# Three experts' weights split where they lie, four parked at half rate, and the router's last steps reordered

## The chip, the cores and the metric

One core of a Trainium2 chip runs the whole kernel. The metric is device time of one launch in microseconds, lower is better.

## The reference

Two blocks, one after the other, on x [4, 512, 256] with a context [4, 1024, 256]:

```python
x = x + tanh(g_xattn) * cross_attention(layernorm(x), ctx)       # 16 heads of 16, softmax over 1024 keys
z = layernorm(x)
shared = swiglu(z @ sw1 + sb1) @ sw2 + sb2                        # one shared expert, 256 wide
probs = softmax(z @ gate_w + gate_b)                              # 8 routed experts
top2 = top_k(probs, 2)
routed = sum over the two experts e of  prob_e * (swiglu(z @ rw1[e] + rb1[e]) @ rw2[e] + rb2[e])
x = x + tanh(g_ffn) * (shared + routed)
```

Everything is float32. The kernel gets near float32 by writing an operand as a high part and a low part and adding three products (high*high, low*high, high*low).

## The kernel before, in words

**Stages.** Phase A (to about 110 us) normalises x, projects keys, values and queries and stores them in bfloat16 parts in DRAM. Attention then runs in 16 units (`UNITS`): 4 batches x 4 groups of 4 heads. The first 12 units are a loop of three batches, the last 4 (batch 3) are written out, with the router of batches 0 to 2 set beside them as stages 0 to 12, one for each key tile k from unit 14's fourth on (`router_stage`, the tables `beside_attention` of TensorE, VectorE and ScalarE). After the last unit come the router of batch 3, the shared expert of all batches (`first` and `second` on TensorE, `silu`, `gate`, `gated_high`, `gated_low`, `base` on the others), the table that lists which tile belongs to which expert (`r_counts`, `r_table`, `r_table_rest`), and then 39 tiles of 128 tokens through their routed experts, each added into `acc` by an indirect DMA. Four DMAs copy `acc` to the output.

**A unit.** Keys and queries of a unit lie in one of four slots of `kq`, 12,288 bytes in each partition. SP loads a slot for the next batch once the unit has ended (`unit_dmas`, 12 DMAs and the values). The unit also needs the row maxima of its scores: VectorE reduces them, TensorE turns them (`turn_max`), ScalarE copies them, GpSimd splits them in three (`split_max`, L585 to L591) and issues three 4 KB DMAs `kq<-msb` (L596). TensorE waits for these three before the first score of the unit, which it takes two key tiles ahead.

**The expert weights.** An expert's weights come as `wexp[e]`, 128 rows of 1,536 floats. For use it needs the last row (held as bias) subtracted from the others, and then the high and the low half, 12,288 bytes in each partition of `wall`. The nine are handled in three ways. The shared expert and one other (`EARLY`) are prepared by GpSimd at once (`prepare`). The other seven (`LATE`) have no room yet: their places in `wall` lie under attention's buffers, four of them under the four slots of `kq`. GpSimd therefore *parks* them: in each of units n = 2 to 8 of its loop (L711 on) it waits for the raw weights, subtracts the last row (`less_last_row`, L672 to L675), makes high and low (L697, L699), stores both to `w_parts` in DRAM (L701, L702, 1.5 MB) and asks for the next raw weights (L708, L666, 1.0 MB with the last row spread over all partitions). SP brings them back by `late_weights` (L454), 1.5 MB each, one at a time, when their places are free: one after each of units 12 to 15, three after the last.

**Queues.** GpSimd's DMAs go out on its own queue, in the order of its program: parking and the three small copies share it. SP's DMAs go out in the order of SP's program. In the last batch that is: output of batch 0 into `a_in` (L481), a late expert, output of batch 1 (L485, for router stage 2), a late expert, output of batch 2, and so on. The router's `r_attn(b)` on TensorE (L1596) turns `a_in`, `r_wo(b)` (L1603) projects it, VectorE's `r_sum(b)` (L1190) adds it to x, `r_scale(b)` normalises it, `r_turn(b)` (L1614) turns it for the logits. `scatter(b)` on GpSimd (L741) writes each batch's rows to their experts' regions, eight indirect DMAs; between the second and the third it blanks rows (L754 to L759), and after the fourth it clears `brow2` (L773).

Of the kernel before, what the change touches and what calls it, by code (L numbers as in the profile page):

```python
# [53 lines left out]
LATE = NE - EARLY  # L54
UNIT = 128
# [16 lines left out]
def build(nc, x, ctx_in, gates, wqkv, bqkv, wo, bo, gate_w, gate_b, wexp, b1, b2, ident, tri, out):  # L72
# [7 lines left out]
    w_parts = dram("w_parts", [LATE, P, 2 * WCOLS], F32)  # L80
# [3 lines left out]
    with ExitStack() as es:  # L84
# [60 lines left out]
        brow2 = sb("brow2", [P, NE, D], BF16, sZ)  # L145
        sZ.close()
        sR = ExitStack()
        sb("raw_shift", [P, QT * D], F32, sR)
        raw2 = sb("raw2", [P, WCOLS], F32, sR)
        sR.close()  # L150
# [50 lines left out]
        kq = nc.alloc_sbuf_tensor_at("kq", [MROWS, NG, HG * (NK + NQ)], BF16, offset=kq_at)  # L201
        kst = kq[:, :, 0:HG * NK].rearrange("r u (h t) -> r u h t", h=HG)
# [61 lines left out]
        wp_hi = sem("staged_hi"); wp_ok = sem("staged_lo"); wp_st = sem("staged_stored"); wl_ld = sem("late_weights_in")  # L264
# [6 lines left out]
        def w_at(e):  # L271
            return LU + WU * e if e < LATE else WU * (e - LATE)
# [7 lines left out]
        def w2(e, part):  # L280
            return wall[:, w_at(e) + 12 * part + 8:w_at(e) + 12 * part + 12]

# [19 lines left out]
        def add_waits(engine, at, n):  # L302

            return nc.values_load_multi_w_load_instructions(
                tab[0:1, at:at + n], engines=(engine,), min_val=16, max_val=16 * TAB)[1]

# [53 lines left out]
        def _(sp):  # L360
# [89 lines left out]
            def late_weights(e, nth):  # L450

                if nth:
                    sp.wait_ge(wl_ld, 16 * nth)
                sp.dma_start(wall[:, w_at(e):w_at(e) + WU].rearrange("p u c -> p (u c)").bitcast(F32),  # L454
                             w_parts[e]).then_inc(wl_ld, 16)
# [43 lines left out]
            late_weights(LATE - 1, NG - 1)  # L499
# [5 lines left out]
            late_weights(0, NG)  # L505
            sp.wait_ge(o_taken, UNITS + 1)
            sp.wait_ge(at_full, NB)
            for e in range(1, LATE - NG):
                late_weights(e, NG + e)

            sp.wait_ge(fill_ok, 2)
            spare_rows = zs[NR * REGION:SLOTS].rearrange("(k p) c -> p k c", p=P)
            sp.dma_start(spare_rows[:, :, 0:264], fill[:, 0:264].unsqueeze(1).to_broadcast([P, SPARES, 264])).then_inc(fill_st, 16)
            sp.dma_start(spare_rows[:, :, 264:272], spare_ids).then_inc(fill_st, 16)
# [14 lines left out]
            sp.dma_start(brow2[0:3], b2_parts.rearrange("s (e c) -> s e c", e=NE)).then_inc(brow_ld, 16)  # L529
# [19 lines left out]
            for i in range(4, TILES_R):  # L549
                load_tile(i)  # L550
# [9 lines left out]
        def _(pool):  # L560
# [97 lines left out]
            def raw_at(e):  # L658
                return raw2[:] if e % 2 else wraw[:, 0]

# [19 lines left out]
            def prepare(nth, e, r):  # L680

                hi, lo = (wall[:, w_at(e) + 12 * part:w_at(e) + 12 * (part + 1)].rearrange("p u c -> p (u c)")
                          for part in range(2))
# [5 lines left out]
            def stage(e):  # L689

                raw, hi = raw_at(e), wraw[:, 1]
                pool.wait_ge(raw_ld[0], 16 * (2 + e))
                less_last_row(1 + e, e, raw)
                if e:

                    pool.wait_ge(wp_st, 32 * e)
                nc.gpsimd.tensor_copy(hi.bitcast(F32R), raw).then_inc(wp_hi, 1)  # L697
                pool.wait_ge(wp_hi, e + 1)
                nc.gpsimd.tensor_tensor(raw.bitcast(F32R), raw, hi, ALU.subtract).then_inc(wp_ok, 1)  # L699
                pool.wait_ge(wp_ok, e + 1)  # L700
                nc.gpsimd.dma_start(w_parts[e, :, 0:WCOLS], hi).then_inc(wp_st, 16)  # L701
                nc.gpsimd.dma_start(w_parts[e, :, WCOLS:2 * WCOLS], raw).then_inc(wp_st, 16)  # L702
                if e + 1 < LATE:
                    raw_in(e + 1)

            def raw_in(e):

                nc.gpsimd.dma_start(raw_at(e), wexp[raw_of(e)]).then_inc(raw_ld[0], 16)  # L708
                last_row_in(1 + e, e)

            for n in range(UNITS - 1):  # L711
# [5 lines left out]
                elif n == 2 + LATE:  # L717
                    scale_bias()
                if n < EARLY:
# [6 lines left out]
                    if n == 1:  # L726
# [4 lines left out]
                elif n < 2 + LATE:  # L731
                    stage(n - 2)
            bias_x(NB - 1)

# [18 lines left out]
            pool.wait_ge(wp_st, 32 * LATE)  # L753
            nc.gpsimd.memset(fill, 0.0).then_inc(fill_c, 1)  # L754
            pool.wait_ge(fill_c, 1)
            nc.gpsimd.tensor_copy(fill[:, 264:272].bitcast(U32), spare[:, 0:1].to_broadcast([P, 8])).then_inc(fill_ok, 1)
            nc.gpsimd.tensor_copy(spare_ids.bitcast(U32), spare[:, 1:1 + SPARES].unsqueeze(2).to_broadcast([P, SPARES, 8])).then_inc(fill_ok, 1)
            pool.wait_ge(fill_ok, 2)
            nc.gpsimd.dma_start(acc[NB * NQ:].rearrange("(k p) d -> p k d", p=P),  # L759
# [1094 lines left out]
```

## Time and profile before

| | us |
|---|---|
| median of three runs | 709.0 |
| lowest, highest | 707.43, 712.6 |
| the profiled execution, whole | 712.7 |
| its span | 710.8 |
| TensorE busy | 632.6 |
| VectorE busy | 483.2 |
| ScalarE busy | 423.9 |
| GpSimd busy | 280.5 |

The span runs from the first to the last instruction of the profiled execution; times in rows are microseconds from its start. What a busy engine is worth differs by stage, so the rows below are by stage. A wait is named by who ended it. "PE" is TensorE's matmul part, "DVE" VectorE, "ACT" ScalarE, "POOL" GpSimd, "SPq" the sequencer that issues SP's DMAs. The mean granted TensorE clock of the whole execution is 0.957 of full speed.

### The profile page before, as it was taken

To read this page: it belongs to the slowest core of one execution; us is meant where nothing else is said; L and a number is where in the kernel's file an instruction comes from. 1 tells how busy PE (TensorE), PEld (TensorE's weight loads), DVE (VectorE), ACT (ScalarE), POOL (GpSimd) and SP (SyncE) were. 2 spreads that over 40 slices of the span, in tenths; PEclk is the share of its full clock that TensorE was granted. 3 is DMA by queue.
4 is the path that set the end of the run, shared out by engine and by line. 5 is a ranking of instruction groups with operands and counts; after the bars stand their busy time and mean duration, and the time that the engine had idled before them with its cause. 6 is when DMAs were issued, how large, how long until landed. Compare 5 with 4: busy or idle time off the path is not lost.

```text
span 710.8 us, 12642 instructions
## 1 busy us (share of the span) xinstructions
PE 632.6 (89%) x3577; PEld 325.0 (46%) x3577; DVE 483.2 (68%) x804; ACT 423.9 (60%) x842; POOL 280.5 (39%) x318
## 2 busy tenths in 40 slices
PE   3996777999989999889899999999986999999990
PEld 3774632333323223223233333335445777888870
DVE  4788876888878768668688888866685564444430
ACT  4775344777767667657677777776741414555550
POOL 2443241433754564453421023302037442656652
PEclk9999997999999999999999999999988999999995
DMA  7999889576578669579557636006069466565645
GB/s 234 351 265 367 172 275 166 81 106 123 153 164 220 178 105 222 167 115 219 153 74 103 103 53 172 1 1 238 2 213 309 155 214 144 101 109 93 95 50 140
DMA packets 83608, 110.29 MB, mean 155 GB/s; under 512 B 16799, under 2 KB 64842, under 8 KB 82605
## 3 DMA queue, kind: packets, MB, share of 16 engines
q1 hardware_dynamic: 70268, 78.34, 47.4%
q0 software_dynamic: 13296, 31.42, 17.4%
q8 instruction: 22, 0.36, 0.2%
q14 instruction: 22, 0.17, 0.1%
HBM read 64.19 MB, written 47.34 MB: 157 GB/s over the span
## 4 chain that ended last, share of the span: by engine, by line
PE 65%; issue 11%; DMA 8%; POOL 6%; DVE 6%; ACT 1%; another core or an unknown queue 1%; POOLq 1%; SPq 0%; ACTq 0%; DVEq 0%
PE psO L1535 15%; PE psS L1508 15%; PE psM L1490 12%; PE psH L1752 7%; DMA kq<-msb 6%; PE psY L1778 3%; POOL parts L603 3%; PE psH L1709 2%; PE psX L1603 1%; PE psX L1741 1%; PE psH L1763 1%; DMA acc<-ysb,ids 1%; PE psO L1578 1%; DMA wA_raw<-wqkv 1%
## 5 line engine op out<-in xcount | busy, mean ns | idle before, releaser
L1142 DVE TENSOR_REDUCE mneg<-psM 128x1 f32<-128x1024 f32 x240 | 282.8, 1220 | 80.9 <-PE psM L1490 80.7
L876 ACT ACTIVATE pr<-psS 128x512 f32<-128x512 f32 x488 | 266.7, 595 | 115.4 <-PE psS L1508 115.4
L1508 PE MATMUL psS<-kq 99*128 99x512 bf16 x488 | 155.2, 392 | 15.5 <-DMA kq<-msb 15.0
L1535 PE MATMUL psO<-pr,vt 128*32 128x512 f32 x1024 | 139.8, 619 | 0.0
L1490 PE MATMUL psM<-kq 96*128 96x512 bf16 x480 | 127.9, 387 | 4.4 <-DVE mneg L1142 2.7
L1508 PEld LDWEIGHTS psS<-kq 99*128 99x128 bf16 x488 | 40.1, 97 | 166.3 <-ACT pr L876 125.8
L585 POOL TENSOR_TENSOR msb<-mcp,none 16x128 bf16<-16x128 f32 x16 | 6.2, 389 | 202.3 <-ACT mcp L853 202.3
L783 POOL DMA_INDIRECT acc<-ysb,ids x39 | 60.2, 1543 | 61.2 <-ACT ysb L999 42.4
L1490 PEld LDWEIGHTS psM<-kq 96*128 96x128 bf16 x480 | 46.7, 98 | 64.0 <-DVE mneg L1142 8.3
L1752 PE MATMUL psH<-wall,zgT 128*128 x234 | 61.0, 396 | 1.4 <-DVE zgT L1373 1.4
L1379 DVE TENSOR_TENSOR rg<-psH,rs 128x256 f32<-128x256 f32 x39 | 16.6, 425 | 57.2 <-ACT rs L987 49.7
L603 POOL TENSOR_TENSOR parts<-kf,parts 128x512 bf16<-128x512 f32 x24 | 30.4, 1283 | 52.6 <-ACT parts L824 52.6
L1752 PEld LDWEIGHTS psH<-wall,zgT 128*128 128x128 f32 x234 | 41.1, 188 | 8.4 <-issue 1.6
L741 POOL DMA_INDIRECT zs<-zx,slot_u x32 | 32.3, 1009 | 16.9 <-issue 10.4
L1535 PEld LDWEIGHTS psO<-pr,vt 128*32 128x32 f32 x1024 | 20.3, 109 | 37.1 <-issue 35.4
L1778 PE MATMUL psY<-wall,gT 128*128 x234 | 37.1, 294 | 0.0
L987 ACT ACTIVATE rs<-psH 128x256 f32<-128x256 f32 x39 | 14.9, 383 | 33.8 <-PE psH L1752 33.8
L1778 PEld LDWEIGHTS psY<-wall,gT 128*128 128x128 f32 x234 | 30.2, 189 | 0.5
L999 ACT ACTIVATE ysb<-psY,zg 128x256 f32<-128x256 f32 x39 | 18.5, 475 | 17.3 <-PE psY L1778 16.0
L1709 PE MATMUL psH<-zT,wall 128*128 128x512 f32 x96 | 27.1, 433 | 1.0 <-issue 0.9
L1448 PE MATMUL psV<-wAH,tH 128*128 128x256 f32 x64 | 15.8, 331 | 11.6 <-DVE tL L1060 11.6
L596 POOL DMA_DIRECT2D kq<-msb x48 | 23.9, 502 | 4.7 <-POOL msb L591 4.7
(250 smaller groups left out, 845.0 us busy)
## 6 DMA issues: line engine op xcount, KB each, us to landing
kq<-k_parts SPq DMA_DIRECT2D x96, 128.0 KB, 7.3
wall<-w_parts SPq DMA_DIRECT2D x7, 1536.0 KB
w_parts<-wraw POOLq DMA_DIRECT2D x11, 768.0 KB, 5.3
v_pad<-vst SPq DMA_DIRECT2D x16, 512.0 KB, 9.0
vt<-v_pad SPq DMA_DIRECT2D x16, 512.0 KB, 10.1
k_parts<-parts SPq DMA_DIRECT2D x16, 384.0 KB, 7.3
kq<-q_parts SPq DMA_DIRECT2D x96, 64.0 KB, 6.6
zg<-zs SPq DMA_DIRECT2D x39, 136.0 KB, 2.3
```

What stands on the lines that cost most here:

```text
L596: nc.gpsimd.dma_start(qst[SROWS + s:SROWS + s + 1, u], msb[:, parity, s, :]).then_inc(m_ld[u], 16)
L603: nc.gpsimd.tensor_tensor(parts[:, c, m, 2], kf[:, m], parts[:, c, m, 1], ALU.subtract).then_inc(k_ok, 1)
L741: nc.gpsimd.indirect_dma_start(out=zs[:, :], out_offset=bass.IndirectOffsetOnAxis(ap=slot_u[:, b, k * QT + t:k * QT + t + 1], axis=0), in_ ...
L783: nc.gpsimd.indirect_dma_start(out=acc[:, :], out_offset=bass.IndirectOffsetOnAxis(ap=ids[:, i:i + 1], axis=0), in_=ysb[:, i % YB], in_off ...
L876: nc.scalar.activation(pr[:, slot, j], score_bank(s, j), ACT.Exp, scale=SCALE).then_inc(e_done, 1)
L1142: V.tensor_reduce(mneg[:, parity, i:i + 1], psM[:, i % 2], X_AXIS, ALU.max, negate=True).then_inc(m_free, 1)
L1490: last = mm(psM[:, i % 2, half * BLK:(half + 1) * BLK], qst[0:SROWS, slot, h, qt * P:(qt + 1) * P], kst[0:SROWS, slot, h, half * BLK:(half ...
L1508: mm(score_bank(s, j), kst[:, slot, j, kt * P:(kt + 1) * P], qst[:, slot, j], start=True, stop=True).then_inc(s_full, 1)
L1535: last = mm(psO[j * VW:(j + 1) * VW, u % 2], vt[:, u, k, j * VW:(j + 1) * VW], pr[:, k % 4, j], start=(k == 0), stop=(k == KT - 1), skip_g ...
L1709: last = mm(psH[:, j, ab], w1(SH, wp)[:, 4 * k + m], zT(b)[:, zp, k], start=(i == 0 and k == 0), stop=(i == 2 and k == DT - 1))
L1752: last = mm(psR[:, i % 2], zgT[:, i % 2, zp, k], wall[:, bass.ds(w + (12 * wp + 4 * k), 4)].rearrange("p a c -> p (a c)"), start=(n == 0 a ...
L1778: last = mm(psQ[:, i % 2, 0:D], gT[:, i % 2, gp, k], wall[:, bass.ds(w + (12 * wp + 8 + 2 * k), 2)].rearrange("p a c -> p (a c)"), start=F ...
```

## The change

The number of parked experts falls from seven to four (`PARKED`); three are `PLACED`. Their raw weights are loaded by SP straight over the `kq` slots of units 12, 13 and 14 as each comes free, and GpSimd splits them there, the low half in the raw weights' own place:

```diff
+            def place(e):
+                raw, row = placed_raw[:, e, WCOLS:2 * WCOLS], placed_raw[:, e, 0:2 * FF]
+                sp.dma_start(raw[0:P - 1], wexp[raw_of(e), 0:P - 1]).then_inc(pl_ld[e], 16)
+                for half in (0, 4 * FF):
+                    sp.dma_start(raw[P - 1:P, half:half + 2 * FF], wexp[raw_of(e), P - 1:P, half:half + 2 * FF]).then_inc(pl_ld[e], 16)
+                sp.dma_start(raw[P - 1:P, 2 * FF:4 * FF], b1_rows[raw_of(e):raw_of(e) + 1]).then_inc(pl_ld[e], 16)
+                sp.dma_start(row, wexp[raw_of(e), P - 1:P, 2 * FF:4 * FF].to_broadcast([P, 2 * FF])).then_inc(pl_ld[e], 16)
...
+            def split_placed(e):
+                hi, lo = w_half(e, 0), w_half(e, 1)
+                raw, row = placed_raw[:, e, WCOLS:2 * WCOLS], placed_raw[:, e, 0:2 * FF]
+                pool.wait_ge(pl_ld[e], 80)
+                nc.gpsimd.tensor_tensor(raw[:, 0:2 * FF], raw[:, 0:2 * FF], row, ALU.subtract).then_inc(pl_c, 1)
+                nc.gpsimd.tensor_tensor(raw[0:P - 1, 2 * FF:4 * FF], raw[0:P - 1, 2 * FF:4 * FF], row[0:P - 1], ALU.subtract).then_inc(pl_c, 1)
+                pool.wait_ge(pl_c, 3 * e + 2)
+                nc.gpsimd.tensor_copy(hi, raw).then_inc(pl_c, 1)
+                pool.wait_ge(pl_c, 3 * e + 3)
+                nc.gpsimd.tensor_tensor(lo, raw, hi.bitcast(F32), ALU.subtract).then_inc(wl_pos, 1)
```

SP's order in the last batch. The first `late_weights` now waits until all three placed experts are split (`wl_pos`), and the stores of the blank rows come ahead of the batch:

```diff
-            sp.wait_ge(wp_st, 32 * LATE)
+            sp.wait_ge(fill_ok, 2)
+            sp.dma_start(spare_rows[:, :, 0:264], fill[:, 0:264]...).then_inc(fill_st, 16)
+            sp.dma_start(spare_rows[:, :, 264:272], spare_ids).then_inc(fill_st, 16)
             for u in range(NG):
-                if u == 2:
-                    load_output(1)
                 unit_dmas(NB - 1, u, True)
                 if u:
                     sp.wait_ge(s_full, HG * KT * (UNITS - NG + u))
-                    late_weights(LATE - NG + u - 1, u - 1)
+                    place(u - 1)
                 if u == 2:
+                    load_output(1)
                     load_output(2)
             sp.wait_ge(s_full, HG * KT * UNITS)
-            late_weights(LATE - 1, NG - 1)
+            sp.wait_ge(wp_st, 32 * PARKED)
+            late_weights(PLACED)
...
-            late_weights(0, NG)
+            late_weights(PLACED + 1)
...
+            late_weights(PLACED + 2)
+            late_weights(PLACED + 3)
```

GpSimd's loop parks in every second unit, loads raw weights in the units between, blanks the rows at n = 11 (that work leaves its place between the second and third scatter), and splits the placed experts from n = 13 on, the third after the loop's last `bias_x`:

```diff
-                elif n < 2 + LATE:
-                    stage(n - 2)
+                elif n in (3, 5, 7, 9):
+                    stage((n - 3) // 2)
+                elif n in (4, 6, 8):
+                    raw_in((n - 2) // 2)
+                elif n >= UNITS - 3:
+                    split_placed(n - UNITS + 3)
             bias_x(NB - 1)
+            split_placed(PLACED - 1)
```

`brow2` is cleared by a ScalarE activation (scale 0) instead of GpSimd and has one more row, so that a register of the table serves two uses. TensorE waits for `wl_pos` by groups of tiles instead of for all late experts at once.

TensorE's order around the end of attention: in the last unit's stages only `r_prefix(0)` is left, and after it

```diff
+            r_logits(2)
+            r_attn(3)
+            r_lturn(2)
             pe.wait_ge(w_ok, EARLY)
-            r_attn(3)
-            first(0, 0)
-            r_prefix(2)
-            r_wo(3)
+            first(0, 0, (0,))
+            r_prefix(1)
+            first(0, 0, (1,))
+            r_wo(3)
+            r_prefix(2)
             first(0, 1)
             first(1, 0)
             r_turn(3)
...
```

with `second(0)` ahead of `r_prefix(3)`, and `second(1)` ahead of `first(3, 0)`. VectorE and ScalarE follow: VectorE's `r_choose(1)`, `r_shift(2)` and `r_slots(1)` move behind the last unit too, `base(0)` goes ahead of the table and `base(1)` ahead of its second half. `r_attn(3)` writes into `psH` instead of `psY`.

## Rows read from the trace of the kernel before

**Rows 1.** Stretches: length, busy of PE, PEld, DVE, ACT, POOL, granted clock, DMA share, GB/s.
```profile
177.04:200.61 23.57, 23.57 (x137) 7.46 (x133) 19.44 (x19) 17.99 (x35) 14.27 (x18) 1.00 0.69 186
200.61:360.06 159.45, 147.85 (x802) 45.28 (x798) 116.63 (x109) 107.95 (x205) 77.96 (x95) 0.96 0.75 166
277.94:305.46 27.52, 25.16 (x137) 7.58 (x133) 19.45 (x19) 18.00 (x35) 13.17 (x17) 0.94 0.77 163
360.06:383.64 23.58, 23.58 (x137) 7.45 (x133) 19.49 (x19) 18.04 (x35) 3.73 (x9) 1.00 0.65 92
```
**Rows 2.** TensorE's waits, 177 to 383: us in total, times, longest.
```profile
PE psS L1508 <- DMA kq<-msb: 11.6, 6, 2.4
```
**Rows 3.** DMA issues by line, median us to landing: 305 to 320, then 360 to 375.
```profile
kq<-msb POOLq DMA_DIRECT2D x3, 4.0 KB, 6.8
...
kq<-msb POOLq DMA_DIRECT2D x3, 4.0 KB, 1.7
```
**Rows 4.** Timeline of POOL: start, duration, line; the first parking, and the last stores.
```profile
190.42 0.57 POOL L701 DMA_DIRECT2D w_parts<-wraw  x1 [0.30 <-POOL wraw L699]
...
191.51 0.54 POOL L708 DMA_DIRECT2D raw<-wexp  x1
...
347.89 0.58 POOL L701 DMA_DIRECT2D w_parts<-wraw  x1 [0.30 <-POOL wraw L699]
```
**Rows 5.** Timeline of TensorE from router stage 2 to the first tile.
```profile
486.42 1.04 PE L1596 MATMUL psX<-idn,a_in 128*128 128x128 f32 x8
...
519.51 1.06 PE L1535 MATMUL psO<-pr,vt 128*32 128x512 f32 x8
...
523.24 1.06 PE L1535 MATMUL psO<-pr,vt 128*32 128x512 f32 x8
...
528.34 1.94 PE L1596 MATMUL psY<-idn,vt 128*128 128x128 f32 x8 [1.15 <-DVE vt L1167]
...
534.60 3.70 PE L1603 MATMUL psY<-wo_s,aT 128*128 128x256 f32 x16
...
549.96 1.97 PE L1614 MATMUL psX<-idn,zx 128*128 128x128 f32 x8 [6.16 <-DVE zx L1209]
...
588.15 1.68 PE L1752 MATMUL psH<-wall,zgT 128*128 x6 [1.36 <-DVE zgT L1373]
```
**Rows 6.** The same stretch on DVE, POOL and SP.
```profile
542.14 1.28 DVE L1190 SCALAR_TENSOR_TENSOR xs<-psY,tg,xs 128x1024 f32<-128x1024 f32 x1 [4.53 <-remote]
...
566.48 0.99 POOL L741 DMA_INDIRECT zs<-zx,slot_u  x1 [6.52 <-DVE slot_u L1261]
...
576.81 1.08 POOL L773 MEMSET brow<- 128x1152 f32 x1
...
580.84 3.11 SPq L543 DMA_DIRECT2D zg<-zs  x4
```
**Rows 7.** Stretches, columns as rows 1: a late expert's load, and the fullest stretch.
```profile
439.40:443.60 4.20, 4.20 (x26) 1.45 (x23) 3.14 (x4) 3.33 (x8) 0.00 (x0) 1.00 0.77 323
550.00:556.00 6.00, 6.00 (x22) 4.86 (x23) 3.11 (x5) 1.84 (x4) 4.76 (x5) 0.66 1.03 341
```
**Rows 8.** Timeline of POOL: the first and last step of an expert's split.
```profile
182.27 1.29 POOL L674 TENSOR_TENSOR wraw<-wraw,aT 128x512 f32<-128x512 f32 x1
...
186.67 3.45 POOL L699 TENSOR_TENSOR wraw<-wraw 128x1536 fp32r<-128x1536 f32 x1
```
**Rows 9.** DMA packets from 578.4 to 578.9, the copy into brow2.
```profile
DMA packets 3, 0.01 MB, mean 28 GB/s; under 512 B 0, under 2 KB 0, under 8 KB 3
```
**Rows 10.** Timeline of SP's DMA issues in the last batch and behind it.
```profile
437.37 0.34 SPq L454 DMA_DIRECT2D wall<-w_parts  x1
...
479.22 0.34 SPq L485 DMA_DIRECT2D a_in<-attn  x1
...
525.11 15.76 SPq L454 DMA_DIRECT2D wall<-w_parts  x3
```
**Rows 11.** DMA issues of the whole span, KB each, median us to landing.
```profile
a_in<-attn SPq DMA_DIRECT2D x3, 512.0 KB, 3.3
```

More of the change, by code:

```diff
@@ L305, in add_waits, with placed @@
                 tab[0:1, at:at + n], engines=(engine,), min_val=16, max_val=16 * TAB)[1]
+        def placed(engine, at, n):
+            return nc.values_load_multi_w_load_instructions(
+                tab[0:1, at:at + n], engines=(engine,), min_val=1, max_val=NE)[1]
         T_W, T_E, T_ROW, T_WAIT = NR, NR + TAB, NR + 2 * TAB, NR + 3 * TAB
@@ L548, in _ @@
             store_base(3)
-            for i in range(4, TILES_R):
+            for i in range(4, 8):
+                load_tile(i)
+            for i in range(8, ZG):
+                load_tile(i)
+            sp.wait_ge(wl_ld, 16 * PARKED)
+            sp.sem_inc(wl_pos, 1 + NE - LATE)
+            for i in range(ZG, TILES_R):
                 load_tile(i)
@@ L701, in stage @@
[L701 to L709, printed above, removed]
+                pool.wait_ge(wp_ok, q + 1)
+                nc.gpsimd.dma_start(w_parts[q, :, 0:WCOLS], hi).then_inc(wp_st, 16)
@@ L902, in r_attn @@
                 for k in range(DT):
[L903 removed]
+                    nc.scalar.activation(aT[:, k], (psX if b < 3 else psH[:, 1])[:, k], ACT.Identity,
                                          bias=bq_s[:, 2, k:k + 1]).then_inc(at_ok, 1)
@@ L1592, in r_attn @@
                     pe.wait_ge(at_ok, 2 * b)
-                src, dst = (a_in, psX) if b < NB - 1 else (a_last, psY)
+                src, dst = (a_in, psX) if b < NB - 1 else (a_last, psH[:, 1])
                 for k in range(DT):
@@ L1698, in second, with first @@
                 last.then_inc(w2_done, 1)
-            def first(b, j):
-                if b:
+            def first(b, j, halves=(0, 1)):
+                if b and 0 in halves:
                     pe.wait_ge(g_ok, 2 * (b - 1) + j + 1)
-                for ab in range(2):
+                for ab in halves:
                     m = 2 * ab + j
@@ L1710, in first @@
                                       start=(i == 0 and k == 0), stop=(i == 2 and k == DT - 1))
-                last.then_inc(h_full, 1)
+                if 1 in halves:
+                    last.then_inc(h_full, 1)
+            r_logits(2)
+            r_attn(3)
+            r_lturn(2)
             pe.wait_ge(w_ok, EARLY)
-            r_attn(3)
-            first(0, 0)
+            first(0, 0, (0,))
+            r_prefix(1)
+            first(0, 0, (1,))
+            r_wo(3)
             r_prefix(2)
-            r_wo(3)
             first(0, 1)
@@ L1720, in _ @@
             r_turn(3)
-            first(1, 1)
+            first(1, 1, (0,))
             r_logits(3)
+            first(1, 1, (1,))
             r_lturn(3)
             first(2, 0)
+            second(0)
+            r_prefix(3)
             first(2, 1)
-            r_prefix(3)
-            second(0)
+            second(1)
             first(3, 0)
-            second(1)
             first(3, 1)
```

155 lines of the change are left out of this document (84 added, 71 removed).

## The prediction

> **What bounds the kernel now.** I read the table of stretches first: in attention TensorE is busy without a gap in a unit that nothing disturbs, 23.57 us long [rows 1]. The six units from 200.61 to 360.06 take 159.45 us, 18.0 more than 6 x 23.57. The waits say why: in each of the six the first score matmul of the next unit waits for the three small copies `kq<-msb`, 11.6 us together [rows 2]; the other 6.4 us are matmuls at a lower clock, as 25.16 us of PE work stand where 23.58 stood, at a granted clock of 0.94 [rows 1]. The copies land 6.8 us after issue in such a unit and 1.7 us in the unit at 360.06 [rows 3]. Parking an expert puts 1.5 MB of stores and, 1.1 us later, 1.0 MB of loads on the copies' queue about 10 us ahead of the next split [rows 4]. Before 177.04 only loads had been queued (the first stores are those of 190.42), before 360.06 only stores (347.89), and neither unit stalled [rows 1, 4]. So the sum of both stalls it, and either alone doesn't.
>
> After attention the order is a chain: batch 3's attention output (L1596, 528.34), its projection, DVE's sum (L1190, 542.14), its turn (L1614, 549.96) and the first tile matmul (L1752, 588.15) [rows 5, 6]. PE waits 6.16 us ahead of L1614. From 588.15 to the end the tiles run without a gap and the change leaves them alone.
>
> **The change, part by part.** *Half-rate parking.* Four experts are parked instead of seven, stores in one unit and loads in the next. Each unit gets what 177.04 or 360.06 had, so the 18.0 us should go. Bounds: 0 to 18.0. I take 18.0, since both halves have a stall-free row of their own. The gain is lost only where landing slips past what the copies have to spare: 6.8 us gave a stall of at most 2.4, so about 4.4 us are free.
>
> *Blank rows.* They leave POOL between scatter(1) and scatter(2) and put 0.95 MB on SP's queue at about 432.8, where the copies of one split are issued. At 341 GB/s [rows 7] that is 2.8 us, behind the 0.5 MB of `a_in`: 0 to 2.4 us (the longest stall before), I take 1.2. The clearing of `brow2` moves to ACT, idle there.
>
> *Placed experts.* Three experts go straight from `wexp` into kq's freed slots, by SP: 127 rows of 6,144 bytes (780 KB), then four small pieces, and POOL splits each in place: 182.27 to 190.12 less a wait of 0.34, so 7.5 us [rows 8]. No copy of 127 rows is in the trace; its price hangs on how many of the 16 DMA engines share it. The load at 439.4 moved 323 GB/s with 0.77 of 16 engines busy, 26.2 GB/s for each [rows 7]. Spread over all, 780 KB take 780/323 = 2.4 us; on one, 780/26.2 = 29.8 us. The small copy into `brow` has three rows and left three packets, one whole row each [rows 9]; every large copy here has 128 or 16 rows, equal shares for 16 engines. 127 is prime: whole rows in equal shares go to one engine only. I take one engine.
>
> The Trainium skill, DMA: Bandwidth & Descriptors, "Why a DMA increments its semaphore by 16 and not by 1", speaks against this part: the engines used are the largest number up to 16 that divides both sides' slowest dimension, and its own example puts 127 partitions on a single one. No large copy here shows it, the three packets agree with it. By it the sum is the one below; without it, the second rival.
>
> What one engine does to the queue: place(0) goes out where the late load did, 437.4 [rows 10]; place(1) a unit later, about 461; then the load of batch 1's output at 479.2, on the same queue, a sixteenth of it (32 KB) on the busy engine. First bytes come some 1.7 us after issue (3.3 to landing [rows 11], less 1.6 for 512 KB at 323 GB/s). 437.4 + 1.7 + 2 x 29.8 + 2 x 0.7 (row pieces) + 1.2 + 0.5 = 501.8. TensorE wants that load for r_attn(1), at 486.42 [rows 5]: it stands still for 15.4 us, all score work of unit 15 behind it. After it the clock will be at its lower level of 1.2 GHz for some microseconds; such a stretch cost 25.16 - 23.58 = 1.6 [rows 1]; I take 2.0. place(0) itself lands at 470, POOL has split it by 478, and the split of unit 15 (477.8) goes on at once. place(2) is issued at 503.8, lands at 536.5 and is split at 544. Behind it stand on POOL the blanking of `b2_sh` and all scatters, on SP the first parked expert.
>
> *Last output first.* Two rankings' work goes behind the last unit. The last value products follow the last but one at 520.6 instead of 523.24; product 1.0, copy 0.6, turn 0.6, DVE 0.7 give the output at about 523.8, PE free for it at 524.6, not 528.34. Then attn 1.0, lturn 1.1, first 2.9, prefix 0.4, projection 3.5 end at 533.5; sum and statistics 3.1, gate and slots 1.6, scale 3.6: L1614 at 541.8 instead of 549.96, 8.2 us earlier, and its eight matmuls took 1.97 us where full clock takes 1.04 [rows 5]: 9.1 us in all, with the rest of PE's work as before. Unknown: DVE began the sum at 542.14 while the projection's modelled end is 538.3; the profile calls the releaser remote [rows 6]. If those 3.8 us are not PE's queue but something that stays, 9.1 becomes 5.3. The scatters: from 544.3, three batches of 10.3 (eight from 566.48 to 576.8 [rows 6]), 0.9 between, then batch 3: done at 586.7, tiles asked for 4.0 later (580.84 after 576.8 [rows 6]), first tile matmul at 594.9. PE's own chain: 588.15 - 9.1 + 15.4 + 2.0 = 596.5. PE's ends later; POOL has 1.6 to spare. The four parked loads, from 544 at about 7.9 each [rows 10], are in by 576.
>
> **Sum**, against the profiled execution's 712.7: -18.0 + 1.2 + 15.4 + 2.0 - 9.1 = 704.2. The median of the runs, 709.0, lies 3.7 lower; if their stalls cost less clock the gain shrinks with them, so I take off about a third: 703.
>
> **Rivals.** (1) *One engine, but slower.* Place: SP's queue. Two copies lie before the `a_in` load, so each microsecond more per copy costs two. At 21 GB/s (341 over 16 at full share [rows 7]) a copy takes 37.1, the stall 30 and the sum 719. From 36.5 us a copy on, the kernel is over 1% slower than before. For it: fully loaded stretches run at that rate. Against it: at those hours little else moves. (2) *The 127 rows are spread.* No stall at r_attn(1), no late split: 704.2 - 17.4 = 686.8, less a part of the 3.7: 685. Against it the prime number. (3) *Half rate doesn't cure the copies.* The unit load alone keeps them late: 18.0 come back, 721. Against it both stall-free rows. (4) *The tail gives only 5.3*: 707; inside my own case.
>
> **How the numbers follow.** Mine, one engine at its full rate, 0.79, its own range 696 to 713 (tail 5.3 or 9.1, clock 0 to 4, median 0 to 3.7 lower). Rival 1 0.07, rival 2 0.11, rival 3 0.03. The range of 693 to 716 leaves out rivals 1 to 3, 0.2. About 1% is what a measurement of this kernel can tell from no change: 701.9 and 716.1. Faster: 0.11 plus 0.33 of mine, 0.44; slower 0.10 with rivals 1 and 3; same 0.46.
>
> **What would show it.** Half rate: `kq<-msb` gone from PE's waits between 200 and 342, units of 23.6 us. Placed: PE waits some 15 us for `a_in<-attn` ahead of L1596's second group, DMA share near 1/16 from 440 to 470 on the old clock, POOL waiting before its splits; if there is no such wait, one engine was wrong and 685 is due. Last output: the last L1596 some 4 us nearer to the last score, the wait before L1614 about 2 us. The prediction fails if the landing of the 780 KB is not near 30 us.

## The result, and the profile after

| | before | after |
|---|---|---|
| median of 10 runs, us | 710.8 (701.3 to 716.7) | 730.8 (726.6 to 736.8) |
| profiled execution, us (span) | 712.7 (710.8) | 730.4 (728.6) |
| mean granted clock of TensorE | 0.957 | 0.950 |

The change makes the kernel slower: after to before is 1.034, interval 1.030 to 1.039. The forecast was 703, range 693 to 716. Executions fall into a faster and a slower state, so each ratio here and below compares executions of the faster state alone, while the medians are of all. Attention did become 17.7 us shorter from its first split to its last, and the stall of 15 us at the late load came as foretold. What was not foretold is how much later the first tile comes behind it.

A unit of attention (columns as in [rows 1]; the answer to its second and third rows), then the waits of the whole execution:

```profile
203.25:226.77 23.52, 23.52 (x137) 7.45 (x133) 19.44 (x19) 18.00 (x35) 12.13 (x14) 1.00 0.54 129
```
```profile
POOL placed_raw L735 <- DMA placed_raw<-wexp: 57.0, 3, 27.9
...
PE psX L1645 <- DMA a_in<-attn: 14.7, 1, 14.7
...
PE psS L1558 <- DMA kq<-msb: 6.9, 4, 4.0
```

The units run at 23.52 us each, all nine between the splits at 203.25 and 414.99. The wait for `kq<-msb`, 11.6 us in [rows 2], is gone from there: what is left, 6.9 us, is 4.0 at the start of attention, where the kernel before waits too, 0.6 at split 3, and 2.2 at and near split 13, which has the blank rows beside its copies. The two new waits are POOL's for the placed experts, 57.0 us, and PE's for the load of batch 1's output.

SP's queue in the last batch (start, duration, line), the answer to [rows 10]:

```profile
421.67 0.29 SPq L471 DMA_DIRECT2D placed_raw<-wexp  x1
422.00 14.32 SPq L473 DMA_DIRECT2D placed_raw<-wexp  x2
...
447.26 0.23 SPq L471 DMA_DIRECT2D placed_raw<-wexp  x1
447.53 19.28 SPq L473 DMA_DIRECT2D placed_raw<-wexp  x2
...
467.75 22.60 SPq L505 DMA_DIRECT2D a_in<-attn  x2
```

and what waits for it, on POOL and on PE:

```profile
455.32 1.27 POOL L735 TENSOR_TENSOR placed_raw<-placed_raw 128x512 f32<-128x512 f32 x1 [11.08 <-DMA placed_raw<-wexp]
...
486.80 1.26 POOL L735 TENSOR_TENSOR placed_raw<-placed_raw 128x512 f32<-128x512 f32 x1 [18.00 <-DMA placed_raw<-wexp]
...
524.56 1.28 POOL L735 TENSOR_TENSOR placed_raw<-placed_raw 128x512 f32<-128x512 f32 x1 [27.92 <-DMA placed_raw<-wexp]
```
```profile
488.02 1.97 PE L1645 MATMUL psX<-idn,a_in 128*128 128x128 f32 x8 [14.67 <-DMA a_in<-attn]
```

The copies of 127 rows are there 33.6, 39.5 and 34.2 us after issue, and the pieces of one row behind them keep the queue from issuing anything for 14 to 19 us.

Two more places cost time. Where POOL splits the last placed expert, a step of DVE's ranking that takes 0.42 us takes 3.68:

```profile
528.69 3.74 POOL L740 TENSOR_TENSOR wall<-placed_raw,wall 128x1536 fp32r<-128x1536 f32 x1
...
529.03 3.68 DVE L1282 TENSOR_TENSOR cmp<-pt 128x256 f32<-128x256 f32 x1
```

And behind the turn of batch 3 (L1666, the answer to L1614 of [rows 5]) PE stands still for 12.24 us:

```profile
550.38 1.09 PE L1666 MATMUL psX<-idn,zx 128*128 128x128 f32 x8 [1.41 <-DVE zx L1254]
...
551.64 1.65 PE L1760 MATMUL psH<-zT,wall 128*128 128x512 f32 x6 [0.17 <-DVE g L1372]
...
563.57 1.07 ACT L946 CAST zT<-psX 128x512 fp32r<-128x512 f32 x2 [15.78 <-remote]
...
565.53 1.02 PE L1679 MATMUL psX<-zT,gwH 128*8 128x512 f32 x2 [12.24 <-issue]
```

The turn ends at 551.5. ACT needs nothing else for its copy, and starts 12.1 us later. The name "remote" is the profile's for a release it can't place; it is the same name as in [rows 6]. In what follows, a signal of PE is called late by the time from the end of PE's matmuls to the start of the reader, or to the semaphore event that the trace holds. The first tile matmul comes at 605.57 (588.15 in [rows 5]).

### The profile page after: what moved, and what is told of

It reads as the page before. It is cut to its first block, busy times and chain, and to the rows that moved or that the text cites. A ratio compares the mean times of both kernels' runs of the same rounds, so it can differ in the third digit from the quotient of the medians.

```text
span 728.6 us, 12669 instructions
## 1 busy us (share of the span) xinstructions
PE 632.7 (87%) x3577; PEld 327.4 (45%) x3577; DVE 486.4 (67%) x805; ACT 425.3 (58%) x843; POOL 272.6 (37%) x302
## 4 chain that ended last, share of the span: by engine, by line
PE 66%; issue 12%; DMA 8%; DVE 5%; POOL 4%; SPq 3%; ACT 1%; POOLq 1%; ACTq 0%; DVEq 0%
PE psO L1585 16%; PE psS L1558 15%; PE psM L1540 13%; PE psH L1809 7%; PE psY L1835 3%; POOL parts L629 3%; DMA a_in<-attn 3%; SPq L473 3%; PE psH L1760 3%; DMA kq<-msb 2%; PE psX L1798 1%; PE psH L1820 1%; DMA acc<-ysb,ids 1%; PE psX L1655 1%; DMA wA_raw<-wqkv 1%
## 5 line engine op out<-in xcount | busy, mean ns | idle before, releaser
L1558 PE MATMUL psS<-kq 99*128 99x512 bf16 x488 | 153.5, 387 | 7.3 <-DMA kq<-msb 6.9
L1585 PE MATMUL psO<-pr,vt 128*32 128x512 f32 x1024 | 136.8, 607 | 0.0
L1044 ACT ACTIVATE ysb<-psY,zg 128x256 f32<-128x256 f32 x39 | 18.5, 475 | 17.9 <-PE psY L1835 16.0
L1760 PE MATMUL psH<-zT,wall 128*128 128x512 f32 x96 | 25.5, 415 | 1.3 <-issue 1.1
```

The source lines that it names most:

```text
L1558: mm(score_bank(s, j), kst[:, slot, j, kt * P:(kt + 1) * P], qst[:, slot, j], start=True, stop=True).then_inc(s_full, 1)
L1585: last = mm(psO[j * VW:(j + 1) * VW, u % 2], vt[:, u, k, j * VW:(j + 1) * VW], pr[:, k % 4, j], start=(k == 0), stop=(k == KT - 1), skip_g ...
L1760: last = mm(psH[:, j, ab], w1(SH, wp)[:, 4 * k + m], zT(b)[:, zp, k], start=(i == 0 and k == 0), stop=(i == 2 and k == DT - 1))
```

## The experiments

Each time is a median; the ratio is to runs of the kernel before on the same chip in the same hour, since that kernel's own median lay between 711.0 and 716.2 in these sets (710.8 beside the changed kernel). Kernels of different sets are best compared by ratio.

| run | set | us | ratio to before, interval |
|---|---|---|---|
| changed kernel | | 730.8 | 1.034, 1.030 to 1.039 |
| e1_spread | 1 | 715.3 | 1.008, 1.000 to 1.016 |
| e2_turn | 1 | 736.0 | 1.038, 1.029 to 1.047 |
| e3_later | 1 | 733.2 | 1.034, 1.025 to 1.042 |
| e4_spread_oldtail | 1 | 716.6 | 1.010, 1.002 to 1.018 |
| e5_pace | 2 | 704.3 | 0.996, 0.991 to 1.000 |
| e6_behind | 2 | 725.0 | 1.020, 1.012 to 1.027 |
| e7_before_pace | 2 | 717.9 | 1.012, 1.002 to 1.021 |
| e8_rest | 3 | 702.1 | 0.995, 0.990 to 1.000 |
| e9_pace_oldtail | 3 | 707.2 | 1.001, 0.997 to 1.005 |
| e10_half | 3 | 702.6 | 0.990, 0.985 to 0.996 |
| e11_shift | 4 | 700.7 | 0.990, 0.985 to 0.994 |
| e12_after_pace | 4 | 720.3 | 1.020, 1.012 to 1.028 |

**e1_spread: is it the 127 rows?**

```diff
-                sp.dma_start(raw[0:P - 1], wexp[raw_of(e), 0:P - 1]).then_inc(pl_ld[e], 16)
+                sp.dma_start(raw[0:112], wexp[raw_of(e), 0:112]).then_inc(pl_ld[e], 16)
+                sp.dma_start(raw[112:P - 1], wexp[raw_of(e), 112:P - 1]).then_inc(pl_ld[e], 16)
```

> Edit: the 127 rows of a placed expert are loaded as 112 rows and 15 rows instead of in one copy; nothing else differs from the changed kernel. Theory A (a 127-row copy is carried by one DMA engine, and that engine is what was late): the copies land within 8 us of their issue instead of 33 to 40, the engine's pieces of the last row no longer hold the queue for 14 to 19 us, the load of batch 1's output is there when PE asks, so its 14.7 us wait and some 2 us of lower clock go, and the splits of the placed experts end before the last unit's output, so the 3.5 us in which DVE stood beside the last split go too: 730.8 - 14.7 - 2 - 3.5 = 710.6, range 707 to 714, if the 12.2 us for which PE stands before the last logits stay as they are. Theory A with that wait only a consequence of the lateness: 698. Rival (the copies are slow because the queues are full, not because of their 127 rows): landing times stay above 25 us and the time stays within 3 us of 730.8.

Measured 715.3, 15.5 less than the changed kernel. SP issues all pieces of a placed expert within 2.2 us (421.38 to 423.5). POOL waits once, 4.2 us instead of 57.0, and is through with the third split at 489.1 instead of 532.4. The third copy, issued at 473.80, is used at 481.51: at most 7.7 us. PE's wait for `a_in` is gone. The same bytes in the same place, in 112 and 15 rows: it was the number of rows. The Trainium skill, DMA: Bandwidth & Descriptors, "Why a DMA increments its semaphore by 16 and not by 1", has 127 partitions on one engine as its own example; 16 engines for 112 rows and 15 for 15 follow from its rule. The landings here agree with it, 33.6 us against at most 7.7.

715.3 lies 1.3 above the range I had expected. It is also no better than before, though attention is shorter and no load is late. The waits (of 440 to 590) show the other cause grown, not gone:

```profile
ACT g L976 <- remote: 23.4, 1, 23.4
DVE xs L1236 <- remote: 5.4, 1, 5.4
ACT zT L947 <- remote: 2.5, 1, 2.5
```

The timeline around the first of them:

```profile
524.44 3.01 PE L1761 MATMUL psH<-zT,wall 128*128 128x512 f32 x12
...
546.04 0.69 ACT L976 ACTIVATE g<-psH,b_s 128x512 f32<-128x512 f32 x1 [23.44 <-remote]
```

PE's matmuls end at 527.5, the reader starts at 546.0: 18.5 us. The trace has PE's semaphore event itself at 546.01, so it is the signal that is late and not the reader. DVE's sum, the second line of the waits, was held in the same way: rows ended at 524.5, signal at 529.7.

**e2_turn: the load ahead of the second copy**

```diff
+                if u == 2:
+                    load_output(1)
                 if u:

                     sp.wait_ge(s_full, HG * KT * (UNITS - NG + u))
                     place(u - 1)
                 if u == 2:
-                    load_output(1)
                     load_output(2)
```

> Edit: one-engine copies as in the changed kernel, but the load of batch 1's output is put ahead of the second copy on SP's queue. It tells the late load apart from the late splits. Theory A: PE's 14.7 us wait for that load goes, POOL still waits for the placed experts (its last split still ends near 532), scatters still begin near 533. With the wait before the last logits as long as it was (12.2 us) 714; without it 703. Theory B (what PE signals is held up for as long as the last weight loads and the scatters run side by side, until 563): PE gets there earlier and waits longer, up to 28 us, and the time stays near 730. Rival of both (the load would be late anyhow, since its parts queue behind the first copy): the wait stays above 10 us, 728 to 731.

Measured 736.0, outside all three. Batch 1's load is now in time, but batch 2's, issued at 481.28 behind the second copy, is not: PE waits 21.22 us for it at 501.4, more than the 14.67 it had saved. In these two orders the stall belongs to the load of 16 engines that is issued while the one engine is behind. The experiment doesn't tell the late load from the late splits, as it was meant to.

**e3_later: the weight loads out of the way**

```diff
-            late_weights(PLACED + 2)
-            late_weights(PLACED + 3)
...
             for i in range(4, 8):
                 load_tile(i)
+            late_weights(PLACED + 2)
+            late_weights(PLACED + 3)
```

> Edit: the loads of the last two parked experts are taken from before the last rankings and put behind the first eight tile loads on SP's queue; all else as in the changed kernel. It tests the 12.2 us for which PE stands at 553 to 565 while ScalarE waits for the turned rows that PE had finished by the trace at 551.5. Theory B (the semaphore is held up by loads of weights running beside the scatters): that wait shrinks below 2 us, the first tile starts near 593 instead of 605.6, and the time is 718.5, up to 726 if the two loads then hold up tile loads by 8 us. Theory C (it is the scatters alone, or PE itself): the wait stays above 8 us, 730 to 734.

Measured 733.2: no gain. From 545 to 562 only the scatters move data, and ACT still waits 15.7 us for the turned rows (PE's turn ends at 548.3, the copy starts at 561.75). My first explanation, weight loads beside the scatters, falls.

**e4_spread_oldtail: the old order behind attention, with quick copies.** The lists `beside_attention` and the order of calls behind them on PE, ACT and DVE are those of the kernel before, and the last output is turned into psY again.

> Edit: as e1_spread, and the order of the work behind the attention on PE, ScalarE and VectorE, with PSUM bank of the last unit's output, is that of the kernel before. Compared with e1_spread it gives what the new order is worth once the copies are quick. By the prediction the new order gives 9.1 us, or 5.3 if a late signal of 3.8 us stays: this kernel 5 to 9 us slower than e1_spread. By theory B (signals held up while loads and scatters run together, so that an earlier arrival only waits longer) the two are within 2 us of each other, or this one is the faster.

Measured 716.6 against 715.3, as theory B had it, though its cause, the weight loads, is gone by e3. In both ACT starts on first(0, 1) at 546.0, though PE had ended it at 527.5 in one and at 531.2 in the other. Whoever comes earlier waits longer.

**e5_pace, e6_behind, e7_before_pace: the scatters.** POOL issues the 24 scatters of three batches in a row, one each 1.29 us, with no more than 1.2 us between the second batch and the third (e1: 515.42 to 536.06, 537.26 to 547.37). e5 breaks the row up; e6 holds all scatters back; e7 does the first part of e5 to the kernel before.

```diff
 # e5_pace (on e1_spread); e7_before_pace: the first wait alone, on the kernel before
             scatter(0)
+            pool.wait_ge(h_full, 2)
             scatter(1)
...
+            pool.wait_ge(zt_full, 4)
             scatter(2)
```
```diff
 # e6_behind (on e1_spread)
+            pool.wait_ge(zt_full, 4)
             scatter(0)
```

> Edit: as e1_spread, with two waits on POOL: the scatters of batch 1 wait for the rows first(0, 1) to be done, those of batch 2 for the turn of batch 3. No work is taken away. In the four kernels so far what PE signals in the stretch of the scatters reaches its waiter up to 18.5 us late (e1_spread: the matmuls of first(0, 1) end at 527.5 by the trace, ScalarE starts on them at 546.0) and only from some 10 us after the first scatter on. Theory D (a long unbroken run of indirect DMAs of POOL holds up PE's signals; a run of eight, 10.3 us, does not): with the run broken in three, ScalarE starts within 2 us of the end of first(0, 1), the turn of batch 3 is near 537 instead of 541.8, the first tile starts near 576 instead of 590.7, and the time is 699, range 695 to 706. Rival E (the signals are late for another reason, the weight loads on SP's queue or ScalarE and PE themselves): the lateness stays above 8 us, and as POOL now waits for late signals the scatters end later too, 716 to 725.

> Edit: as e1_spread, with all scatters behind the turn of batch 3. Before that turn POOL issues no indirect DMA at all, while the loads of the late weights run as before (509 to 541). Theory D: no signal of PE is over 2 us late until the turn, which comes at 533 to 537; after it the scatters run unbroken for 41 us, to 576 to 580, and set the start of the tiles near 586 to 590: 708 to 713. Rival E (the weight loads are the cause): signals between 520 and 541 are as late as in e1_spread, the turn is near 542 or later, the scatters end near 585 and the time is above 717.

> Edit: the kernel before, and only the one wait on POOL that puts the scatters of batch 1 behind first(0, 1). Its trace has PE's signals 3.8 us late behind the matmuls of the output projection (end 538.3, signal 542.1) and 7.5 us late behind first(0, 1) (541.1 to 548.6). Theory D: both come within 1 us, the turn of batch 3 comes 3 to 4 us earlier and the time falls by 2 to 5 us against the kernel before, to 706 to 709. Rival E: no change in the lateness, and the scatters of batch 1 end 6 to 13 us later, which is covered or costs up to 5 us: 711 to 716.

e6 is the clearest, though it is slow (725.0; I had 708 to 713). Until the scatters start, with the same weight loads running, ACT follows PE at once; some seven scatters on, it no longer does. Its timeline, ACT and POOL:

```profile
525.82 0.69 ACT L977 ACTIVATE g<-psH,b_s 128x512 f32<-128x512 f32 x1 [5.54 <-PE psH L1762]
...
532.33 1.08 ACT L948 CAST zT<-psX 128x512 fp32r<-128x512 f32 x2 [4.85 <-PE psX L1668]
...
533.25 1.10 POOL L790 DMA_INDIRECT zs<-zx,slot_u  x1 [21.26 <-PE psX L1668]
...
564.20 0.99 POOL L790 DMA_INDIRECT zs<-zx,slot_u  x1 [0.31 <-issue]
...
567.72 0.69 ACT L977 ACTIVATE g<-psH,b_s 128x512 f32<-128x512 f32 x1 [23.15 <-remote]
```

PE ends the rows ACT reads at 525.82 at 525.8, and the turn at 532.3: no lateness. In the row of scatters from 533.25 to 565.2 the rows ended at 537.2 are read at 537.27, those ended at 541.2 2.2 us late, the signal of second(0), ended at 544.5, is up at 561.9, and rows ended at 555.5 are read at 567.7. The scatters end at 579.2, as I had it; PE's chain, held up, ends at 593.0 and sets the start of the tiles, which I had not. So the signals came as the expectation's main case had them, and the time as its rival had it. PE itself slows down too: twelve matmuls of first(2, 1) that take 3.0 us elsewhere are spread over 7.8 (547.7 to 555.5), with gaps the profile calls issue:

```profile
549.79 1.86 PE L1762 MATMUL psH<-zT,wall 128*128 128x512 f32 x4 [1.00 <-issue]
```

e5 measured 704.3, 5 above my figure and inside the range. Of its two waits only the first makes a break, 2.5 us behind the first batch; the second is met by then and leaves the 1.2 us as they were. So its rows are one of 8, one of 16 and the last batch by itself, and those of e12 are the same, with 2.0 us. ACT starts on first(0, 1) at 525.53, in the moment it ends, 20.5 us earlier than in e1; the turn is at 533.58. Late still are three signals in the last row of eight scatters (4.2, 5.1 and 2.3 us) and some before (1.6 in the first eight and 2.6 just behind them; 1.6, 3.2 and 4.6 in the third batch).

e7: both signals named come on time (542.4 and 545.1), and the turn follows r_attn(3) by 17.3 us instead of 21.6: 4.3 us, where 3 to 4 were foretold. Then scatters 2 and 3 run from 559.8 to 581.4 with a break of only 0.9 us, again a row of 16; the signal of rows ended at 568.6 comes at 579.5, and the gain is gone: 717.9. The lateness moved with the row of scatters; the time didn't fall, and here I was wrong.

**e8_rest, e9_pace_oldtail, e10_half**

```diff
 # e8_rest (on e5_pace)
             r_table()
+            r_table_rest()
             gate(3, 0)
             base(1)
-            r_table_rest()
```
```diff
 # e10_half (on e8_rest), in scatter(b)
                 for k in range(2):
+                    if b == NB - 1 and k:
+                        pool.wait_ge(h_full, 2 * NB)
```

e9_pace_oldtail is e4_spread_oldtail with the two waits of e5_pace.

> Edit: as e5_pace, with VectorE's second part of the tile table put straight behind the first, out of the place between base(1) and gate(3, 1). In e5_pace it ran for 4.0 us at 566.9 to 570.9 while PE waited for gate(3, 1), and VectorE had been idle from 557.3 to 565.0. If PE's chain sets the start of the tiles, as it does in e5_pace (second(3) ends at 576.6, the first tile's turn is at 576.8 with its rows long there), the time falls by 4 us from 704.3 to 700.5, range 698 to 703. Rival: the tile table or the landing of the rows set the start, and nothing changes: 703 to 705.

> Edit: as e5_pace (spread copies, scatters in three runs), with the order behind the attention that the kernel before has. Compared with e5_pace it gives what the new order is worth once signals come in time; the prediction had 9.1 us for it. If that holds, 713. If the order itself brings nothing, and e4_spread_oldtail against e1_spread was no accident of the late signals, 702 to 706. Compared with the paced kernel before (717.9) it gives what parking and blank rows bring, 16.8 us by the prediction, less what the splits on POOL cost VectorE beside the last batch (in e5_pace 3.5 us more busy time of VectorE over the stretch): 702 to 705 by that sum.

> Edit: as e8_rest, with the second four scatters of batch 3 behind first(3, 1). In e5_pace three signals of PE in the run of eight scatters at 551.9 to 562.8 came 4.2, 5.0 and 2.5 us late and ScalarE stood 8.95 us for one of them. Theory D (an unbroken run of indirect DMAs holds the signals up from its later part on): a run of four delays none by over 1.5 us, PE's chain ends 5 us earlier than in e8_rest, and the landing of the tiles' rows, 5 us later than there, becomes the bound: 698 to 701. Rival F (any indirect DMA holds them, however short the run): the signals stay 4 us late and the later scatters add 3 to 5 us to e8_rest: 703 to 706.

e8: 702.1, in the range; by ratio it is no different from e5, so the 4 us are not shown. e9: 707.2, that is 2.9 slower than e5 (3.8 us by the ratios), between the two figures of the expectation. Against e7 it is 10.7 faster (7.5 by the ratios), not 16.8. But its signals do not all come in time. In the old order of work the two waits leave, behind a first row of 8, all of the other 24 scatters in one row, with 1.2 and 1.0 us between its batches (531.51 to 542.13, 543.37 to 553.42, 554.41 to 564.46). There ACT waits for the rows of second(0), which PE ended at 551.4:

```profile
566.20 1.14 ACT L988 CAST gH<-g 128x512 fp32r<-128x512 f32 x2 [14.82 <-remote]
```

and PE's own matmuls of second(1), which take 3.5 us in e5, are spread from 554.74 to 569.5:

```profile
557.59 0.37 PE L1745 MATMUL psX<-wall,zT 128*128 128x256 f32 x1 [1.04 <-issue]
...
561.88 0.37 PE L1742 MATMUL psX<-b_sh,uone 128*128 128x256 bf16 x1 [0.84 <-issue]
...
565.43 1.07 PE L1745 MATMUL psX<-wall,zT 128*128 128x256 f32 x4 [1.54 <-issue]
```

So e9 against e5 compares two orders with two different rows of scatters, and doesn't give what the new order is worth with every signal in time. Up to the turn of batch 3 the signals of e9 do come in time:

```profile
535.05 1.10 PE L1664 MATMUL psX<-idn,zx 128*128 128x128 f32 x8 [1.60 <-DVE zx L1257]
```

That is 1.5 us behind e5's turn (533.58), 1.8 if both are counted from r_attn(0). The prediction had 8.2 us for this stretch.

e10: 702.6. Of three signals of PE during a row of four scatters and behind it, the two that ACT waits for come at once, and one, ended at 559.5, is up at 562.1, 2.6 us late, over the 1.5 I had allowed:

```profile
556.40 0.99 POOL L792 DMA_INDIRECT zs<-zx,slot_u  x1 [4.61 <-DVE slot_u L1311]
...
560.28 0.99 POOL L792 DMA_INDIRECT zs<-zx,slot_u  x1 [0.30 <-issue]
...
562.32 0.69 ACT L980 ACTIVATE g<-psH,b_s 128x512 f32<-128x512 f32 x1 [2.09 <-PE psH L1765]
```

PE ends the rows ACT reads here at 562.3. Another, of rows ended at 547.1 in the row of 16 before it, is read at 553.0, 5.9 us late. The time is that of e8: PE's chain ends earlier, the rows of the tiles later.

**e11_shift, e12_after_pace**

```diff
 # e11_shift (on e8_rest)
             bias_x(NB - 1)
+            pool.wait_ge(zn_ok, 2)
             split_placed(PLACED - 1)
```

e12_after_pace is the changed kernel, one-engine copies and all, with the two waits of e5_pace.

> Edit: as e8_rest, with the split of the last placed expert on POOL behind the normalised rows of batch 1 (some 490), 9 us later than the 480.9 of e8_rest. It tests why VectorE's tiny steps of batch 1's scale took 1.31 and 3.29 us instead of 0.17 there: each ended within 0.05 us of the end of a tensor operation on POOL (484.95 beside 484.93, 488.47 beside 488.46). Theory G (VectorE and POOL do not work on two SBUF operands at the same time, so a small step of VectorE waits for POOL's whole operation): the long steps move with the split, none is left at 482 to 489, PE's idle time of 3 us at 480 to 492 shrinks to under 1, and where they now fall VectorE has 7 us to spare: the time falls by 2 to 3 us from 702.1, to 699 to 700; or by nothing, if they fall into the ranking that PE waits for. Rival (the steps are long for a reason of their own, a semaphore for one): they stay where they were, and the time too.

> Edit: the changed kernel with its one-engine copies, and only the two waits on POOL that break the scatters in three runs. It takes the second cause alone out of the changed kernel. There POOL's scatters start at 533, 20 us later than with spread copies, since the split of the third placed expert ends at 532. By theory D PE's 12.2 us before the last logits fall below 3 us: 730.8 - 10 = 721, range 716 to 724. If the scatters, started that late and now with gaps, set the start of the tiles (run 1 533 to 544, run 2 546 to 556, run 3 556 to 567, run 4 from 567 to 578, rows landing at 583 to 587) they do not cost anything against PE's chain, which ends near 593. If the two causes are not separate (the late copies hold the signals up too): 728 to 731.

e8's rows that gave rise to e11:

```profile
485.01 3.45 POOL L741 TENSOR_TENSOR wall<-placed_raw,wall 128x1536 fp32r<-128x1536 f32 x1
```
```profile
485.18 3.29 DVE L1254 TENSOR_TENSOR nt<-nt,veps 128x4 f32<-128x4 f32 x1
```

In e11 no step of DVE from 482 to 489 is long, and the long one has moved along: it ends at 494.41, POOL's split at 494.38.

```profile
490.90 3.48 POOL L741 TENSOR_TENSOR wall<-placed_raw,wall 128x1536 fp32r<-128x1536 f32 x1
...
492.84 1.57 DVE L1250 TENSOR_SCALAR veps<-mv 128x4 f32<-128x4 f32 x1
```

PE's busy time in the stretch 480 to 492, e8 and then e11:

```profile
480.00:492.00 12.00, 8.89 (x52) 5.24 (x52) 11.45 (x28) 6.43 (x13) 7.44 (x4) 1.00 0.00 1
```
```profile
480.00:492.00 12.00, 10.86 (x70) 6.49 (x70) 10.20 (x37) 7.49 (x15) 5.08 (x4) 1.00 0.00 0
```

Two microseconds more work of PE in the same stretch. 700.7 is the lowest median, against the 699 to 700 I had expected, and faster than the kernel before by 1% (0.6 to 1.5); by ratio it is level with e10, and its interval overlaps e8's, so a gain on e8 is not shown.

e12: 720.3, inside its range, and 10.5 us less than the changed kernel by medians and by ratios. Its copies are still those of one engine, and the signal of the turn, 12.1 us late in the changed kernel, comes at once:

```profile
550.45 1.09 PE L1668 MATMUL psX<-idn,zx 128*128 128x128 f32 x8 [1.47 <-DVE zx L1256]
```
```profile
551.58 1.08 ACT L948 CAST zT<-psX 128x512 fp32r<-128x512 f32 x2 [4.75 <-PE psX L1668]
```

The two causes are separate: 15.5 for the copies (18.5 by the ratios), 10.5 for the scatters' row.

## Why the prediction was wrong

**Half-rate parking: right.** 18.0 foretold. Split 13 comes at 414.99 instead of 430.68, 15.7 earlier, and split 1 had come 2.0 later (131.98 to 130.00, before the change touches anything): 17.7.

**Blank rows: right.** 1.2 foretold; the next score waits 2.0 us for the copies of split 13.

**One engine for 127 rows: right.** 32.6 us from issue to landing foretold for place(0), 33.6 measured; a stall of 15.4 at r_attn(1), 14.67 measured; the third split done at 544 on the clock of before, which is 16.8 earlier here, 527.2, and it was 532.4. Not foretold: SP's queue stands with the one-row pieces. I read it as costing nothing, since the load behind them had to wait for the engine anyway; no run tests that.

**The tail: the failed step.** The sum had 9.1 us for the new order, "with the rest of PE's work as before". PE's chain was to reach the first tile at 596.5, or 579.7 with attention 16.8 shorter. It did at 605.57, 25.9 later, and the missed time on the whole is 26.2 (704.2 to 730.4, both of the profiled execution). By places:

- 8.0 us up to the turn of batch 3 (542.4 on the same reckoning, measured 550.38). 3.7 of them were there before r_attn(1): 473.35 is 13.1 earlier than in [rows 5], not 16.8, and 2.0 of that is the start. 3.3 are DVE's step of 3.68 instead of 0.42 beside POOL's split. I had counted a split at 7.5 us of POOL's time and at nothing for DVE.
- 17.9 us from the turn to the first tile, where nothing was foretold: 12.24 for the late signal of the turn, and most of the rest for the next two of that kind (PE's rows ended at 587.2 are read at 591.4) and for DVE's tile table, which the change puts between base(1) and gate(3, 1).

For POOL's path the prediction had 4.2 us from the tiles' request (590.7) to the first tile (594.9). No row gives these: [rows 6] and [rows 5] have 7.3, from 580.84 to 588.15, and 7.1 was measured (598.51 to 605.57). With 7.3 that path would have come to 598.0, 1.5 behind PE's 596.5; it isn't where the prediction failed.

The row that should have warned me stood in the prediction: the 3.8 us "remote" ahead of DVE's sum [rows 6]. I took it for a constant, present or absent, 5.3 or 9.1. It was the visible end of something that grows. In the trace of before a second signal, of rows ended at 541.1, comes 7.5 us late, at 548.6. ACT waited for it, but nothing that PE waits for hung on it, so the critical view didn't show it. The new order put ACT's copy of the turn, which PE does wait for, under such a signal. e5, e6 and e12 show that the late signals come with a long row of scatters and go when the row is broken up by a wait; breaks of 0.9 to 1.2 us between batches, as in e1, e7 and e9, were not enough, those of 2.0 and 2.5 us in e12 and e5 were. The longest delays go with the length of the row: 18.5 us in a row of 24 (e1), 10.9 in one of 16 (e7), 5.6 in one of 8 (e8, e11), 2.6 in one of 4 (e10). e3 and e6 show that the weight loads aren't needed for it.

**The range.** All four rivals priced transfers or one term of the tail. None had the tail's other engines getting slower, so the range ended at 716. The warnings for the 15 us stall and the 18.0 gained were both met, and both together left the forecast nearly right about every transfer (the third split was 5.2 us later than reckoned) and wrong about the time.

**What the parts are worth.** From the changed kernel: copies over 16 engines, -15.5 (e1); the row of 24 scatters broken up into 8 and 16, -10.5 on it (e12), -10.9 on e1 (e5, 9.0 by the ratios); the new order of the tail: 3 to 4 us between e9 and e5, but with late signals in e9's row of 24 scatters, so its worth with all signals in time was not measured; up to the turn, where they are in time, it is 1.5 to 1.8 us of the 8.2 foretold. The rest, from 704.3 to 700.7, is within what separate sets can tell; only the comparison of each with before is firm.

**Open.** Why a long row of indirect DMAs holds up PE's signals, and in e6 PE's own issue, is not shown: the runs tell when it happens, not by what path. Every timed execution here was a recorded one, and in those stretches records of POOL's register moves are missing as well (in e1 the last one on record is at 524.46, and the first signal that is long late is of rows ended at 524.5), so whether recording has a part in it can't be told. The ends of PE's matmuls are modelled in the profile: a late signal and a matmul that itself ended late can't be told apart here. Nor is it wholly explained why e9 gains 8 to 11 us on e7 and not 16.8: its row of 24 scatters comes with some 11 us more for PE's second(1), where e7 has a row of 16; from r_attn(0) to r_attn(3) it takes 56.3 us, the kernel before 50.2, and DVE's held steps beside the second and third split are the part of it that the rows show.

## What to carry to other kernels

Before you take a row count that 16 doesn't divide, cut the copy: 112 and 15 rows landed within 7.7 us where 127 took 33.6. A wait that the profile can't place is not a constant: look at the late signals beside it that the critical view doesn't show, and ask what your new order will hang on them. When work moves to POOL, price what it does to DVE; where it issues transfers, look at what becomes of PE's signals meanwhile: 24 scatters in a row cost this kernel 10 us more than a row of 8 and one of 16.

## What the runs showed of the hardware

- In a row of indirect DMAs of POOL (one each 1.29 us) PE's signals, counted from the modelled ends of its matmuls, are on time or at most 0.9 us late up to the sixth, 1.7 to 5.2 us late at the seventh to ninth (changed kernel, e1, e6), and up to 18.5 us late further on (e1). The longest delay in or just behind a row was 18.5 in one of 24 (e1; 14.8 in e9), 10.9 in one of 16 (e7; 7.5 in the kernel before), 5.6 in one of 8 (e8, e11) and 2.6 in one of 4 (e10), and some signals of the shorter rows were on time. Breaks of up to 1.2 us between batches are counted into the row, as they didn't end the lateness (e7, e9); breaks of 2.0 (e12) and 2.5 us (e5) did. In e1 DVE waited up to 1.2 us for its own.
- Some DVE instructions that only work on SBUF wait for the end of POOL's current tensor operation, up to 3.7 us for one of 0.2 or 0.4. Not all do: in the changed kernel a reduction (L1275, 0.17 us) and a reciprocal (L1276, 0.18 us) kept their times beside POOL's cast of 527.14 to 528.61. DVE's sums from PSUM (1.28 us) and its statistics (1.41 us for four) were not longer beside the same operations. The Trainium skill, GPSIMD Engine Reference, "Key points", says that the two engines share their SBUF interfaces and names two-input instructions and a two-port mode. The ends of held instructions fit it: they lie within 0.05 us of the end of POOL's operation in e8 and e11, and within 0.3 us in the changed kernel (532.71 and 532.43). That the wait lasts until the end of the operation is what the rows add.
- Behind a copy that one engine carries, SP's next copy of one row isn't issued for 14 to 19 us in the changed kernel, and for 15.2 and 26.3 us in e2.
